# Weights in pairs of 1 MB, the input pack in one transfer, and the head's steps in halves

### What is the reference?

```python
x = x + tanh(g_xattn[0]) * attention(layernorm(x), ctx, mask)     # softmax(q ctx^T / 16) ctx; masked, 0 where nothing is valid
x = x + tanh(g_ffn[0]) * moe0(layernorm(x))                       # 8 experts, 256 -> 1024 -> 256, gelu, the best 2, with biases
x = x + tanh(g_xattn[1]) * attention1(layernorm(x), ctx, ctx)     # sigmoid(q^T ctx / sqrt(128)) over features, no softmax
x = x + tanh(g_ffn[1]) * moe1(layernorm(x))                       # 64 experts, 256 -> 176 -> 256, silu, the best 6, and a shared gated expert of 352
```

### What was edited?

All of the pack but the second router's weights comes in one transfer, of 4,592 bytes for each partition, on the queue that also carries the weights; everything in the head waits for it. The second router's 64 KB come after the weights of the first layer. Up weights v+1 and down weights v lie side by side in memory and come as one transfer of 1 MB into one of 12 slots. In the head the exponential is issued ahead of the context copy, the sum of its row is made by VectorE instead of ScalarE's accumulator, and the attention's read, the sum into x, the transpose and the copy go in two halves of 128 features. In the attention of the second layer half of the gather into the transposed x is put behind the product that spreads the mean.

```diff
 SH_PAD = SH_CHUNKS * P
 SH_UP, SH_DOWN = KD * 2 * SH_PAD, SH_CHUNKS * D
 
-UP_SLOTS, DOWN_SLOTS, SPLIT_SLOTS, HID_SLOTS = 14, 10, 6, 3
+PAIR_SLOTS, SPLIT_SLOTS, HID_SLOTS = 12, 6, 3
 
 
 X_T, CTX_T, X, MASK = 0, D, 2 * D, 3 * D
-CTX, GATE0, GATE1 = MASK + S // 4, MASK + S // 4 + D, MASK + S // 4 + D + KD * E0
-GATE_B = GATE1 + KD * E1
+CTX, GATE0, GATE_B = MASK + S // 4, MASK + S // 4 + D, MASK + S // 4 + D + KD * E0
 B1 = GATE_B + E0
 GAINS = B1 + FIRST1 * CHUNKS
-PACK = GAINS + 4
+GATE1 = GAINS + 4
+PACK = GATE1 + KD * E1
 
 WARM_START, WARM_SCORE0, WARM_SOFTMAX0, WARM_NORM1, WARM_NORM2 = 7, 2, 5, 0, 2
...
 
-        up_sb = sb("up_sb", [P, UP_SLOTS, KD, UNIT])
-        down_sb = sb("down_sb", [P, DOWN_SLOTS, DOWN])
+
+        weights_sb = sb("weights_sb", [P, PAIR_SLOTS, UP + DOWN])
         split = sb("split", [P, SPLIT_SLOTS, 2, DOWN], F32R)
...
+        def up_of(v):
+            return weights_sb[:, (v - 1) % PAIR_SLOTS, 0:UP].rearrange("p (k f) -> p k f", k=KD)
+
+        def down_of(v):
+            return weights_sb[:, v % PAIR_SLOTS, UP:UP + DOWN]
+
         block = stack.enter_context(nc.Block())
 
         @block.sync
         def _(sp):
-            def load_up(v):
-                if v >= UP_SLOTS:
-                    sp.wait_ge(up_done, ups_through(v - UP_SLOTS))
-                sp.dma_start(up_sb[:, v % UP_SLOTS].rearrange("p k f -> p (k f)"), w_up[v]
-                             ).then_inc(up_in[v % UP_SLOTS], 16)
-
-            def load_down(v):
-                if v >= DOWN_SLOTS:
-                    sp.wait_ge(w_lo, v - DOWN_SLOTS + 1)
-                sp.dma_start(down_sb[:, v % DOWN_SLOTS], w_down[v]).then_inc(down_in[v % DOWN_SLOTS], 16)
-
-            sp.dma_start(packed[:, X_T:CTX_T], pack[:, X_T:CTX_T]).then_inc(first_in, 16)
-            sp.dma_start(packed[:, X:CTX], pack[:, X:CTX]).then_inc(second_in, 16)
-            sp.dma_start(packed[:, CTX:PACK], pack[:, CTX:PACK]).then_inc(third_in, 16)
-
-            load_up(0)
+            def load_pair(v):
+
+                if v >= PAIR_SLOTS - 1:
+                    sp.wait_ge(up_done, ups_through(v - PAIR_SLOTS + 1))
+                if v >= PAIR_SLOTS:
+                    sp.wait_ge(w_lo, v - PAIR_SLOTS + 1)
+                if v < UNITS - 1:
+                    sp.dma_start(weights_sb[:, v % PAIR_SLOTS], w_pairs[v]).then_inc(pair_in[v % PAIR_SLOTS], 16)
+                else:
+                    sp.dma_start(down_of(v), w_last).then_inc(pair_in[v % PAIR_SLOTS], 16)
+
+            sp.dma_start(packed[:, 0:GATE1], pack[:, 0:GATE1]).then_inc(pack_in, 16)
+            sp.dma_start(up_of(0).rearrange("p k f -> p (k f)"), w_first).then_inc(first_up_in, 16)
             for v in range(FIRST1):
-                if v + 1 < FIRST1:
-                    load_up(v + 1)
-                load_down(v)
+                load_pair(v)
+            sp.dma_start(packed[:, GATE1:PACK], pack[:, GATE1:PACK]).then_inc(gate1_in, 16)
             sp.dma_start(sh_up_sb[:].rearrange("p k f -> p (k f)"), w_sh_up).then_inc(sh_up_in, 16)
             sp.dma_start(sh_down_sb[:], w_sh_down).then_inc(sh_down_in, 16)
             for v in range(FIRST1, UNITS):
-                load_up(v)
-                load_down(v)
+                load_pair(v)
             sp.wait_ge(x_final, 1)
             sp.dma_start(out, xs).then_inc(stored, 16)
...
             def up(v):
                 task = ups_through(v) - 1
                 dst = free_bank(task)
-                pe.wait_ge(up_in[v % UP_SLOTS], 16 * (v // UP_SLOTS + 1))
+                if v == 0:
+                    pe.wait_ge(first_up_in, 16)
+                else:
+                    pe.wait_ge(pair_in[(v - 1) % PAIR_SLOTS], 16 * ((v - 1) // PAIR_SLOTS + 1))
                 for c in range(CHUNKS):
                     for k in range(KD):
+                        if v == 0 and c == 0:
+                            pe.wait_ge(x_kept, k + 1)
                         if v == 1 and c == 0:
                             first_use(0, k)
-                        m = nc.tensor.matmul(dst[:, c * S:(c + 1) * S], up_sb[:, v % UP_SLOTS, k, c * P:(c + 1) * P],
+                        m = nc.tensor.matmul(dst[:, c * S:(c + 1) * S], up_of(v)[:, k, c * P:(c + 1) * P],
                                              (xr_t if v == 0 else xt)[:, k, :], start=k == 0, stop=k == KD - 1)
                     if v == 0 and c == 1:
                         spread_deviation(1)
...
 
+            def gather_turned(k):
+
+                for h in range(KD):
+                    m = nc.tensor.matmul(ps_up[0][:, h * S:(h + 1) * S], score1[:, k, h * P:(h + 1) * P],
+                                         ctx_tg[:, k, :], start=False, stop=k == KD - 1 and h == KD - 1)
+                return m
+
             def gate(layer):
                 dst = (ps_m[:, 0:E0], ps_o[1][:, D:D + E1])[layer]
...
-            pe.wait_ge(first_in, 16)
+            pe.wait_ge(pack_in, 16)
             for k in range(KD):
                 m = nc.tensor.matmul(ps_a[:, 0:S], mean_of[:], x_in_t[:, k, :], start=k == 0, stop=k == KD - 1)
             m.then_inc(mean_done, 1)
             keep_warm(WARM_SCORE0)
-            pe.wait_ge(ctx_t_in, 16)
             pe.wait_ge(xc_ready, 1)
             for k in range(KD):
                 m = nc.tensor.matmul(ps_o[0][:, 0:S], xc_t[:, k, :], ctx_t[:, k, :], start=k == 0, stop=k == KD - 1)
@@ -363,18 +375,16 @@
             keep_warm(WARM_SOFTMAX0)
             pe.wait_ge(probs_ready, 1)
             nc.tensor.transpose(ps_b[:, 0:S], probs[:], ident[:]).then_inc(probs_turned, 1)
-            pe.wait_ge(third_in, 16)
             pe.wait_ge(probs_t_ready, 1)
             pe.wait_ge(ctx_c_ready, 1)
-            nc.tensor.matmul(ps_o[1][:, 0:D], probs_t[:], ctx_c[:], start=True, stop=True).then_inc(read0_done, 1)
+            for k in range(KD):
+                nc.tensor.matmul((ps_o[1], ps_a)[k][:, 0:P], probs_t[:], ctx_c[:, k * P:(k + 1) * P], start=True,
+                                 stop=True).then_inc(read0_done, 1)
             nc.tensor.matmul(ps_m[:, 0:D], probs_t[:], ctx_sb, start=True, stop=True).then_inc(read0_plain, 1)
             keep_warm(WARM_NORM1)
-            pe.wait_ge(x_ready, 1)
-            for k in range(KD):
-                m = nc.tensor.transpose(ps_up[0][:, k * S:(k + 1) * S], xn[:, k * P:(k + 1) * P], ident[:])
-            m.then_inc(x_turned, 1)
-
-            pe.wait_ge(x_kept, 1)
+            for k in range(KD):
+                pe.wait_ge(x_ready, k + 1)
+                nc.tensor.transpose(ps_up[k][:, 0:S], xn[:, k * P:(k + 1) * P], ident[:]).then_inc(x_turned, 1)
             up(0)
             up(1)
             gate(0)
@@ -406,21 +416,20 @@
                 nc.tensor.matmul(ps_turn[k][:, 0:D], xn[:, k * P:(k + 1) * P], ctx_sb, start=True, stop=True
                                  ).then_inc(score1_done, 1)
             pe.wait_ge(ctx_tg_ready, 1)
-            for k in range(KD):
-                pe.wait_ge(score1_ready, k + 1)
-                for h in range(KD):
-                    m = nc.tensor.matmul(ps_up[0][:, h * S:(h + 1) * S], score1[:, k, h * P:(h + 1) * P],
-                                         ctx_tg[:, k, :], start=False, stop=k == KD - 1 and h == KD - 1)
-            m.then_inc(x_turned, 1)
-            pe.wait_ge(sums_ready, KD)
-            for k in range(KD):
+            pe.wait_ge(score1_ready, 1)
+            gather_turned(0)
+            for k in range(KD):
+                pe.wait_ge(sums_ready, k + 1)
                 m = nc.tensor.matmul(ps_o[0][:, 0:S], score_sum[:, k:k + 1].broadcast_to([P, P]),
                                      ctx_tg_mean[:, k, :], start=False, stop=k == KD - 1)
             m.then_inc(mean_spread, 1)
+            pe.wait_ge(score1_ready, KD)
+            gather_turned(1).then_inc(x_turned, 1)
             for k in range(KD):
                 m = nc.tensor.matmul(ps_m[:, 0:D], ctx_tg[:, k, :], score1[:, k, :], start=False, stop=k == KD - 1)
             m.then_inc(read1_done, 1)
             pe.wait_ge(xc_ready, 2)
+            pe.wait_ge(gate1_in, 16)
             gate(1)
             up_shared_part(0)
...
             def upper_weights(v):
-                act.wait_ge(down_in[v % DOWN_SLOTS], 16 * (v // DOWN_SLOTS + 1))
+                act.wait_ge(pair_in[v % PAIR_SLOTS], 16 * (v // PAIR_SLOTS + 1))
                 if v >= SPLIT_SLOTS:
                     act.wait_ge(down_done, place(v - SPLIT_SLOTS) + 1)
-                nc.scalar.activation(split[:, v % SPLIT_SLOTS, 0, :], down_sb[:, v % DOWN_SLOTS, :], ACT.Copy
+                nc.scalar.activation(split[:, v % SPLIT_SLOTS, 0, :], down_of(v), ACT.Copy
                                      ).then_inc(w_hi, 1)
 
             def upper_shared():
...
+            act.wait_ge(max_ready, 2)
+            nc.scalar.activation(probs[:], masked[:], ACT.Exp, bias=neg_max[:], scale=score_scale[:]
+                                 ).then_inc(probs_ready, 1)
             act.wait_ge(ctx_low_ready, 1)
```

(57 more changed lines are left out.)

### Where does the old version spend its time?

One profiled execution on the slowest core, in us unless ns is written; L12 is line 12 of the kernel. 1 busy time (PEld: TensorE's weight loads), 2 busy tenths in 40 slices (PEclk: granted clock), 3 DMA queues, 4 the chain that ended last, 5 costly groups with the idle time before them and its releaser, 6 DMA issues.

```text
span 150.1 us, 2926 instructions; the slowest of 8 cores (149.0 to 150.2 us)
## 1 busy us (share of the span) xinstructions
PE 143.1 (95%) x1103; PEld 135.6 (90%) x1103; DVE 111.7 (74%) x198; ACT 92.3 (61%) x169; POOL 4.9 (3%) x14
## 2 busy tenths in 40 slices
PE   7969999999999997989999999999999999999992
PEld 7949999989999996978899999999999999999991
DVE  1466899878686768977589988787687886778862
ACT  3174967655567468848749877655776656766330
POOL 2101400000000000001100000000000000000000
DMA  5899999999999999999999999999999999910001
GB/s 114 205 306 321 334 335 336 334 334 335 334 334 300 278 297 364 316 321 352 329 319 331 338 333 333 312 306 349 336 305 326 343 321 335 320 70 0 0 4 35
DMA packets 11982, 42.01 MB, mean 280 GB/s; under 512 B 1336, under 2 KB 1984, under 8 KB 11968
## 3 DMA queue, kind: packets, MB, share of 16 engines
q1 hardware_dynamic: 11808, 41.68, 85.8%
q10 hardware_dynamic: 160, 0.14, 0.3%
HBM read 41.69 MB, written 0.13 MB: 279 GB/s over the span
## 4 chain that ended last, share of the span: by engine, by line
PE 78%; DMA 14%; ACT 2%; DVE 2%; issue 1%; SPq 0%; DVEq 0%
PE ps_up L283 37%; DMA down_sb<-in_w_down 14%; PE ps_o L320 13%; PE ps_o L322 7%; PE ps_o L309 3%; PE ps_up L256 3%; PE ps_o L311 3%; PE ps_o L310 3%; PE ps_up L295 2%; DVE packed L633 1%; PE ps_up L412 1%; ACT split L449 1%; DVE split L573 1%; ACT hid L471 1%; PE ps_m L421 1%
## 5 line engine op out<-in xcount | busy, mean ns | idle before, releaser
L283 PE MATMUL ps_up<-xt,up_sb 128*128 128x128 f32 x592 | 71.9, 275 | 0.0
L283 PEld LDWEIGHTS ps_up<-xt,up_sb 128*128 128x128 f32 x592 | 69.1, 192 | 0.8
L573 DVE TENSOR_TENSOR split<-down_sb,split 128x1024 fp32r<-128x1024 f32 x38 | 46.4, 1220 | 6.3 <-ACT split L449 6.3
L449 ACT ACTIVATE split<-down_sb 128x1024 fp32r<-128x1024 f32 x38 | 40.1, 1056 | 14.2 <-DMA down_sb<-in_w_down 14.2
L320 PE MATMUL ps_o<-split,hid_hi 128*128 128x512 f32 x84 | 31.8, 413 | 0.0
L583 DVE TENSOR_TENSOR hid_lo<-hid,hid_hi 128x512 fp32r<-128x512 f32 (+1 forms) x38 | 26.0, 684 | 1.0 <-ACT hid_hi L459 0.5
L482 ACT ACTIVATE act_sb<-ps_up 128x512 f32<-128x512 f32 x21 | 12.5, 596 | 19.2 <-PE ps_up L283 19.2
L643 DVE TENSOR_TENSOR hid<-act_sb,comb_t 128x512 f32<-128x512 f32 x21 | 14.5, 691 | 12.7 <-ACT act_sb L482 12.7
L322 PE MATMUL ps_o<-split,hid_lo 128*128 128x256 f32 x84 | 23.4, 279 | 0.0
L309 PE MATMUL ps_o<-split,hid_hi 128*128 128x256 f32 x68 | 20.4, 301 | 1.2 <-DVE packed L633 1.1
L471 ACT ACTIVATE hid<-ps_up,packed 128x128 f32<-128x128 f32 x60 | 17.0, 365 | 5.7 <-PE ps_up L283 5.7
(11 more groups left out here) (145 smaller groups left out, 80.6 us busy)
## 6 DMA issues: line engine op xcount, KB each, us to landing
up_sb<-in_w_up SPq DMA_DIRECT2D x38, 512.0 KB, 19.3
down_sb<-in_w_down SPq DMA_DIRECT2D x38, 512.0 KB, 19.2
sh_up_sb<-in_w_sh_up SPq DMA_DIRECT2D x1, 768.0 KB, 20.6
sh_down_sb<-in_w_sh_down SPq DMA_DIRECT2D x1, 384.0 KB, 20.2
packed<-in_pack SPq DMA_DIRECT2D x1, 238.0 KB, 5.0
packed<-in_pack SPq DMA_DIRECT2D x1, 144.0 KB, 4.0
packed<-in_pack ACTq DMA_DIRECT2D x1, 128.0 KB, 3.3
packed<-in_pack SPq DMA_DIRECT2D x1, 128.0 KB, 3.1
```

What stands on the lines that cost most here:

```text
L283: m = nc.tensor.matmul(dst[:, c * S:(c + 1) * S], up_sb[:, v % UP_SLOTS, k, c * P:(c + 1) * P], (xr_t if v == 0 else xt)[:, k, :], start=k ...
L449: nc.scalar.activation(split[:, v % SPLIT_SLOTS, 0, :], down_sb[:, v % DOWN_SLOTS, :], ACT.Copy).then_inc(w_hi, 1)
L573: nc.vector.tensor_tensor(split[:, slot, 1, :], down_sb[:, v % DOWN_SLOTS, :], split[:, slot, 0, :].bitcast(F32), ALU.subtract).then_inc(w ...
```

### How fast was the old version?

| | |
|---|---|
| median time | 154.24 us |
| profiled execution, its own time | 151.99 us |
| span of the slowest core in it (all cores 149.0 to 150.2) | 150.1 us |
| granted clock of the cores, mean | 0.989 to 1.0 |
| TensorE busy, 1103 matmuls | 143.1 us (95%) |
| VectorE busy | 111.7 us (74%) |
| ScalarE busy | 92.3 us (61%) |
| up products of all units (L283, 592 matmuls) | 71.9 us |
| moved in the first three of 40 slices (3.75 us each) | 114, 205, 306 GB/s |
| mean rate of the transfers | 280 GB/s |
| up and down weights, 38 transfers of 512 KB each | 19.3 and 19.2 us from issue to landing |
| pieces of the pack, 128, 128, 144 and 238 KB | 3.1, 3.3, 4.0 and 5.0 us |

### What happened to the run time?

New time over old: 1.0116, so slower.

The changed kernel takes 154.28 us (median of 22 runs), the kernel before 152.05 us (median of 22 runs beside it; the 154.24 us, from its first three runs, lie at the upper end of them). The ratio is 1.0116, with a 95% interval of 1.0096 to 1.0136: the change makes the kernel slower by 1.2%, about 1.8 us (the medians of all runs are 2.2 us apart). In some executions the cores of one die are granted a lower clock and the time is longer (two of 22 took 175 us here), and the ratio counts only the 16 executions of the changed kernel within 1.5% of its fastest. The profiled execution of the changed kernel took 155.13 us, somewhat above its median; a second profile of the same kernel, of 154.14 us, shows the same spread of its cores (147.7 to 151.9 us) and is read in the first experiment.

What follows compares the result with a forecast made beforehand. Away from the head TensorE's pace bounds the kernel, with head and weight supply as close limits. Head (core 7 1.2 us better, core 3 0.2 worse), supply 0.5 to 1, gather at most 0.3: net about 0.6 of 154.24, so 153.6, range 152.4 to 155.0.

Steps and rivals of the forecast that it cites:

- the pack lands at 5.2 us: Head: the mean product waits for the whole pack, 0.57 MB at 114 GB/s, estimated at 5.2 us; before, near 4.4.
- core 7 to gain 1.2 us: Head: up products at 5.2 + 6.3 = 11.5 us, 1.2 us better on core 7, 0.2 worse on core 3.
- The 6.3 us from the mean product to the up products: Head: core 3's 6.9 us less about 0.6, from accumulator read (0.19), half the 0.49 us sum, and perhaps 0.15.
- The strongest way to slower: Head, worst core: pack near 7.4 us, up products near 13.7, time 155.3; slower overall had chance 0.24.
- The supply of weights: End of first layer: earlier issue (about 0.9 us), router's 64 KB out of the way and long rows give 0.5 to 1 us.
- The two limits: The head and the supply of weights at the end of the first layer lie close together as limits.
- The reordered gather: Second layer's attention: moving half of the gather saves at most the 0.3 us copy.

Runs made afterwards that it cites:

- the first experiment: The changed kernel run again as it is, beside the kernel before on the same chip: 154.62 us against 152.16, ratio 1.0121.

### Why was the prediction wrong?

The prediction was 153.6 us, 0.6 under the time then known of the kernel before, with 0.24 for slower by over 0.5%. The kernel became 1.2% slower. That the figure measured, 154.28, lies in the stated range is luck: the range was built on the first three runs of the kernel before, which were high (154.24; its median over 22 runs is 152.05). The direction was wrong.

**The main cause: the pack in a single transfer.** With the pack alone put back into four transfers, and the halves, the pairs and the late router's weights kept, the kernel took 151.3 us where the changed kernel took 154.62 and the kernel before 152.16 on the same chip. The single pack costs 2.8 to 3.3 us (3.3 by these medians, 2.8 without the three longest of its ten executions); all else in the change gains 0.9 (ratio 0.9898, 95% interval 0.9826 to 0.9969). Of the 0.9 about 0.4 is seen on cores at full clock, 148.8 for 149.2 us, and pairs alone give the same 0.4; the rest goes with short drops of the granted clock, which each of the 13 executions of the kernel before on that chip had on some core and none of the four with the pack in four transfers.

**The step that failed first: the pack lands at 5.2 us, taken as one landing for all cores, with the up products 6.3 us later.** The estimate came from the mean rate of the first slice. In two profiles of the changed kernel the mean product starts between 4.56 and 6.58 us, and at up to 7.30 us in the kernel before with the single pack alone. In the kernel before, with a first piece of 128 KB, it started at 4.20 to 4.25 on all eight cores. In the first profile three of eight cores beat the estimate and ended at 147.6 to 148.1 us, 1.9 to 2.1 us sooner than the same cores before; but the time is the slowest core's, so the latest of eight landings counts, not the mean one. The prediction reckoned core 7 to gain 1.2 us and it lost 3.2 in the profile (up products at 15.88 instead of 12.68).

**The 6.3 us from the mean product to the up products held only at TensorE's full pace.** There the accumulator read and half of the steps are saved, as forecast: 6.3 us on core 5 in the first profile of the changed kernel (4.60 to 10.89) and 6.57 with four transfers on core 4 (4.20 to 10.77), for 7.1 on core 3 before (4.21 to 11.32; the prediction counted 6.9, from 4.42). On the cores with a late pack it took 7.1 to 9.3 us, on most of them over 8.3. The zero products at the start end at 4.4 us, and TensorE then stands idle until the pack is there. In one execution a core that waited 0.24 us ran its next ten zero products in 1.36 us, and a core that waited 0.73 us needed 2.48: half a microsecond of landing became 2.75 us at the first up product. With twice as many zero products at the start the kernel took 151.78 us instead of 154.62, on another chip, and its worst up products started at 13.2 instead of 15.2 us, although the mean product started as late as 7.17. So of some 4 us that the worst core loses in the head (15.2 against 11.3 with four transfers), about 2 are the low pace and about 2 the late start, by an estimate from these starts. What puts a core at the low pace is open: in the two profiles of the changed kernel ten of eleven cores that waited 0.73 us or more had it, one that waited 1.50 us did not.

The granted clock is given as 1.00 in these stretches of both cores compared, so it is the durations that tell: 0.14 us for each of ten zero products on the one core, 0.25 on the other. On four other cores the clock itself is given as 0.50 for 3 to 10 us; one of them, at 0.50 from about 8 to 18.5 us, was the slowest of its execution (153.3 us). The Trainium skill, "TensorE: Matmul & The Clock Gate", section "What's actually happening", has the array's clock at 1.2 or 2.4 GHz by how busy the engine has been of late; the factor of two agrees, and the core that waited 1.50 us and ran at full pace shows that idle time alone does not tell the level. Its section "Seeing it yourself" warns that the recorded clock events can be unreliable, which also agrees, with 1.00 recorded at half pace.

**The strongest way to slower was named, and priced too low.** It had the worst core's pack at 7.4 us, the up products at 13.7 and the time at 155.3, outside the prediction's own range of 152.4 to 155.0. The worst mean products started at 6.5 to 7.3 us, sooner than that; but the worst up products came at 15.2 to 15.9, as TensorE's pace was taken to be unchanged. The worst of eight cores decides in every execution, and in none of 22 did it end before 150.6 us, the slowest of the kernel before at 150.2 in its profile. That made this the likely case, not a side case of 0.24.

**The supply of weights was judged rightly in direction and a little too low.** The forecast was 0.5 to 1 us sooner. From the start of the up products to the end, core 5 took 138.05 us before (11.55 to 149.6) and 136.7 after (10.89 to 147.6), 1.3 less, of which some 0.16 lie in the middle. With pairs alone, the rate between 16 and 50 us rose on every core, by 10 GB/s on core 5 (328 to 338), and ScalarE's waits for weights fell from 10.0 to 5.7 us on core 3. The pairs, to which the prediction gave no gain, thus have a part: 0.4 us at the end of cores at full clock (148.8 for 149.2). The sources that it did name, earlier issue and the pack's longer rows, were not timed apart, but they are not refuted. On one chip the two cores with an early single pack took 137.0 and 137.1 us from their up products to the end, the eight with four transfers 137.0 to 139.0 (mean 138.2). That the other cores were then late, and asked for less, is a rival that no run excludes. The Trainium skill, "DMA: Bandwidth & Descriptors", section "Bandwidth", advises transfers of 1 MiB or more; the trace agrees, with 3 to 4% more for 1 MB than for 512 KB while the queue is full (mean of the cores 342.5 for 330.5 GB/s).

**The two limits were seen rightly:** that the head and the supply of weights at the end of the first layer lie close together. With the pack in four transfers the up products start 4 us before the worst ones of the single pack, but the time falls by about 3 only: core 4 there took 139.0 us from its up products to the end (10.77 to 149.8), core 7 of the changed kernel 136.7 (15.19 to 151.9). An early head is partly given back to the supply.

**The reordered gather** in the attention of the second layer, which was allowed at most 0.3 us, gained 0.16 (11.15 for 11.31 us on that stretch of core 7).

### What carries over to other kernels?

A first transfer should hold only what the first step needs: joined transfers save issue time (the first pair of weights was issued at 1.63 us, with four transfers at 2.57), but the whole chain then starts with the last byte, and on the slowest of the cores. Where TensorE waits for an input, try keeping its zero products going until the latest landing seen on any core, not the typical one (151.78 for 154.62 us here, though on another chip; the pack in four transfers did a little better, 151.3), and look for zero products that stand in the queue ahead of work on the chain, as they cost nearly twice when the pace is low (2.48 for 1.36 us). A gain in one part (here 1.3 us in the supply) can hide behind a loss in another, so the parts of a change should be timed apart.

### What did the runs show that was not expected?

- A core whose pack came half a microsecond later (0.73 for 0.24 us of idle time) lost 2.25 us beyond that before the first up product, with the granted clock recorded as 1.00 on both cores. Yet another core, after 1.50 us of idle time, ran at full pace.
- The same transfer of 574 KB, issued at 0.74 us on all cores, let the mean product start at 4.6 us on one core and 6.6 on another of one execution; which cores are late changes from one execution to the next.
- The low pace also comes with a mean product that starts on time, and then in the granted clock: with pairs alone, eight up products took 2.07 us on core 7, where 1.16 is usual, and in the kernel before 1.88 us on core 2, with the granted clock at 0.56 to 0.59 between 11 and 15 us. Every one of 13 executions of the kernel before on one chip had at least one core with a mean clock of 0.989 or less.
- Transfers of 1 MB instead of two of 512 KB, equally many bytes and equally busy DMA engines, moved 338 to 345 GB/s instead of 326 to 335.
- On a chip that grants about 0.9 of the clock, a unit takes TensorE 3.73 us instead of 3.21 on the slower die, which sets the time. No gain from the halves and pairs could be seen there (164.52 against 164.27 us).
